# Cross-attention and routed experts: load order, weight parts of the prologue, and where the causal mask is added

### Which function is being tuned?

```python
x = x + xattn(ctx, ctx, layernorm(x), mask, W_merge, b_merge)
h = layernorm(x)
rw = gating(h, sim_matrix, gates)                  # (b, t, 16) softmax over open experts
q = einsum('bte,bted->btd', rw, einsum('btc,ecd->bted', h, q_proj))   # k, v alike, d = 64
scores = einsum('bqd,bkd->bqk', q, k) / 8
scores = where(causal, scores, -inf)
attn = einsum('bqk,bkd->bqd', softmax(scores), v)
mixed = attn[:, :, None, :] * rw[..., None]
x = x + einsum('bted,edc->btc', mixed, o_proj)
```

### What does the change do?

- SyncE: the load of the next merge block, asked for in slots 17, 19, 21 and 23, is issued ahead of the x2 store, the context loads and the x loads of the slot, behind them before.
- Tile 5's cross-attention score (the first one inside the slots) is computed in whole float32 from the loaded tile, without high and low copies, as those of tiles 0 to 4 are.
- ScalarE and VectorE split the weight parts and make the gate bias at other places of the prologue; all of ScalarE's parts are now ahead of the slots.
- The causal mask stays a float32 tile of its own. VectorE adds it to the diagonal block in the score bank ahead of the row maximum; the matmul and the two float32r copies for it are gone.

```diff
-W_AHEAD = 6
+WHOLE = 6
...
+                        if qkv and k in G_AT:
+                            n = TILES * b + G_AT[k] + 1
+                            if live(n, N_TILES - TILES):
+                                load_merge(n, (G_AT[k] + 1) % TILES)
                         if prepare and g == SUM_SLOT + 1:
                             keep_x2(t + 1)
...
-                        if qkv and k in G_AT:
-                            n = TILES * b + G_AT[k] + 1
-                            if live(n, N_TILES - TILES):
-                                load_merge(n, (G_AT[k] + 1) % TILES)
...
-                    if n == 2:
+                    if n == TILES - 1:
                         pool.wait_ge(sim_floored, 1)
...
# ScalarE, prologue
-                w_high(1)
-                w_high(2)
+                for g in range(1, 5):
+                    w_high(g)
                 copy_rows(0)
+                w_high(5)
+                w_high(6)
                 slice_high(1)
-                for g in range(3, W_AHEAD):
-                    w_high(g)
+                w_high(7)
...
-                        if qkv and is_first(b) and k + W_AHEAD < PAIRS:
-                            w_high(k + W_AHEAD)
...
-                            act.activation(ident_r[:], ident[:], ACT.Copy).then_inc(const_ready, 1)
-                            act.activation(causal_r[:], causal_f, ACT.Copy).then_inc(const_ready, 1)
...
-                        if cross and g == X1_HIGH_SLOT:
+                        if cross and g == X1_HIGH_SLOT and not is_whole(t1):
                             turned_high(t1, p1)
...
# VectorE, prologue
                 x1_low(3, 3, 1)
+                dve.wait_ge(gate_e_made, 1)
+                link(dve.tensor_scalar(gate_e, gate_e, 1.0, None, ALU.add))
+                link(dve.reciprocal(gate_e, gate_e))
+                link(dve.tensor_scalar(neg_sig[:], gate_e, -1.0, None, ALU.mult))
+                low_ctx()
+                slice_low(0)
+                dve.wait_ge(ld_x[TILES], 32)
+                x1_moments(TILES, 0, x_first[TILES])
                 dve.wait_ge(sim_rooted, 1)
                 for c in range(KC):
                     last = dve.tensor_tensor(sim_f[:, c, :], sim_f[:, c, :], sim_rn, ALU.mult)
                 last.then_inc(sim_normed, 1)
-                low_ctx()
-                slice_low(0)
-                dve.wait_ge(ld_x[TILES], 32)
-                x1_moments(TILES, 0, x_first[TILES])
                 G_low(0)
+                w_low(0, 0)
                 x2_moved = add_x2(None)
                 row_stats(x2_moved)
-                w_low(0, 0)
                 dve.wait_ge(sim_hi, 1)
                 dve.tensor_tensor(simn[1], sim_f, simn[0].bitcast(F32), ALU.subtract).then_inc(sim_lo, 1)
+                w_low(0, 1)
                 normalise(0, 0)
-                w_low(0, 1)
+                w_low(1)
                 low_rows(0)
-                w_low(1)
-                dve.wait_ge(gate_e_made, 1)
-                link(dve.tensor_scalar(gate_e, gate_e, 1.0, None, ALU.add))
-                link(dve.reciprocal(gate_e, gate_e))
-                link(dve.tensor_scalar(neg_sig[:], gate_e, -1.0, None, ALU.mult))
                 w_low(2)
+                w_low(3)
                 slice_low(1)
-                w_low(3)
...
# VectorE, scores
                             dve.wait_ge(scored, TILES * ab + i + 1)
+                            own_block = score_bank(i, ab)[:, i * P:(i + 1) * P]
+                            link(dve.tensor_tensor(own_block, own_block, causal[:], ALU.add))
                             link(dve.tensor_reduce(neg_mx[i % 2][:, 0:1], score_bank(i, ab)[:, 0:(i + 1) * P], AX.X, ALU.max,
                                                    negate=True))
...
# TensorE
                         if cross and g == X1_SCORE_SLOT:
-                            x1_score(t + X1_LEAD, (j + 1) % 2)
+                            if is_whole(t + X1_LEAD):
+                                x1_whole_score(t + X1_LEAD)
+                            else:
+                                x1_score(t + X1_LEAD, (j + 1) % 2)
...
                             pe.matmul(bank[:, cols], q, qkT[:, 1, cols], start=True, stop=False, skip_group_check=True)
-                            pe.matmul(bank[:, i * P:(i + 1) * P], ident_r[:], causal_r[:], start=False, stop=False,
-                                      skip_group_check=True)
                             last = pe.matmul(bank[:, cols], q, kT_lo[:, cols], start=False, stop=True,
                                              skip_group_check=True)
```

More of the change, by code:

```diff
@@ L180, in cross_attention_then_experts_kernel @@
         ident = sb("ident", [P, P])
-        ident_r = sb("ident_r", [P, P], F32R)
-        causal_r = sb("causal_r", [P, P], F32R)
+        causal = sb("causal", [P, P])
         rev = sb("rev", [P, E])
@@ L248, in cross_attention_then_experts_kernel @@
         sim_ss, sim_rn, gate_e, half_e = [scratch[0][:, (2 * KC + n) * E:(2 * KC + n + 1) * E] for n in range(4)]
-        ones_f, causal_f = scratch[1][:, 0:P], scratch[1][:, P:2 * P]
+        ones_f, causal_f = scratch[1][:, 0:P], causal[:]
         ctx_f = [spread[:, 4 + 2 * n:6 + 2 * n, :].rearrange("p a l -> p (a l)")[:, 0:KC * CP].rearrange(
@@ L268, in cross_attention_then_experts_kernel @@
         pool_init, dve_init = sem("pool_init"), sem("dve_init")
-        const_ready = sem("const_ready")
         gate_e_made = sem("gate_e_made")
@@ L308, in cross_attention_then_experts_kernel @@
         own_done = sem("own_done")
-        MOVES, HIS, OWN_STEPS = 24, 14, 4 * (3 + 5) + 4
+        MOVES, HIS, OWN_STEPS = 24, 14, 4 * (3 + 5) + 8
         LOOP = B - 4
@@ L334, in live, with is_whole @@
             return not isinstance(n, int) or n < limit_n
+        def is_whole(t1):
+            return isinstance(t1, int) and t1 < WHOLE
         def job_lists(k, b, qkv, lead):
@@ L788, in body @@
                         t1, p1, q1 = t + X1_LEAD, (j + 1) % 2, (j + 1) % TILES
-                        if qkv and is_first(b) and k + W_AHEAD < PAIRS:
-                            w_high(k + W_AHEAD)
                         if qkv and is_first(b) and k == SCORE_4_SLOT:
                             moves.step()
-                        if qkv and is_first(b) and k == PAIRS:
-                            act.wait_ge(pool_init, 7)
-                            act.activation(ident_r[:], ident[:], ACT.Copy).then_inc(const_ready, 1)
-                            act.activation(causal_r[:], causal_f, ACT.Copy).then_inc(const_ready, 1)
                         if qkv and is_first(b) and k in WO_AT:
@@ L898, in turned_low @@
                 def turned_low(t1, p):
-                    dve.wait_ge(xt_hi, t1 - X1_LEAD + 1)
+                    dve.wait_ge(xt_hi, t1 - WHOLE + 1)
                     dve.tensor_tensor(hT[p][1][:], XT[p][:], hT[p][0][:].bitcast(F32), ALU.subtract).then_inc(xt_lo, 1)
@@ L920, in x1_limit @@
                     bank = psT[moves.bank()]
-                    if isinstance(t1, int) and t1 < X1_LEAD:
+                    if is_whole(t1):
                         dve.wait_ge(x1_scale_ready, t1 + 1)
@@ L1146, in body @@
                             dve.wait_ge(scored, TILES * ab + i + 1)
+                            if is_first(ab) and i == 0:
+                                dve.wait_ge(pool_init, 7)
+                            own_block = score_bank(i, ab)[:, i * P:(i + 1) * P]
+                            link(dve.tensor_tensor(own_block, own_block, causal[:], ALU.add))
                             link(dve.tensor_reduce(neg_mx[i % 2][:, 0:1], score_bank(i, ab)[:, 0:(i + 1) * P], AX.X, ALU.max,
@@ L1249, in x1_score @@
                 def x1_score(t1, p):
-                    bank = next_bank(xt_lo, t1 - X1_LEAD + 1, has_high=False)
+                    bank = next_bank(xt_lo, t1 - WHOLE + 1, has_high=False)
                     for c in range(KC):
@@ L1260, in x1_whole_score @@
                 def x1_whole_score(n):
-                    bank = next_bank(ld_xt[n], 16, has_high=False)
+                    if n < X1_LEAD:
+                        bank = next_bank(ld_xt[n], 16, has_high=False)
+                        tile = xt_first[n]
+                    else:
+                        bank = next_bank(xt_in, 16 * (n - X1_LEAD + 1), has_high=False)
+                        tile = XT[1][:]
                     if n == 0:
@@ L1267, in x1_whole_score @@
                     for c in range(KC):
-                        last = pe.matmul(bank[:, 0:C], xt_first[n][:, c * P:(c + 1) * P], ctx_f[n // TILES][:, c, 0:C],
+                        last = pe.matmul(bank[:, 0:C], tile[:, c * P:(c + 1) * P], ctx_f[n // TILES][:, c, 0:C],
                                          start=(c == 0), stop=(c == KC - 1))
@@ L1377, in body @@
                             pe.wait_ge(moved_lo, qk_moved[i])
-                            if is_first(ab) and i == 0:
-                                pe.wait_ge(const_ready, 2)
```

### Where does the old version spend its time?

One profiled execution on the slowest core, in us unless ns is written; L12 is line 12 of the kernel. 1 busy time (PEld: TensorE's weight loads), 2 busy tenths in 40 slices (PEclk: granted clock), 3 DMA queues, 4 the chain that ended last, 5 costly groups with the idle time before them and its releaser, 6 DMA issues.

```text
span 896.2 us, 15900 instructions
## 1 busy us (share of the span) xinstructions
PE 871.1 (97%) x4872; PEld 814.1 (91%) x4872; DVE 637.3 (71%) x1946; ACT 225.0 (25%) x567; POOL 127.2 (14%) x335
## 2 busy tenths in 40 slices
PE   6689999999999999999999999999999999999998
PEld 5689999999999999999999999999999999999996
DVE  6888868777586786767768577775767667576674
ACT  5522322213131222213212132221322112121131
POOL 5121111211011110111102011110111201011100
PEclk9799999999999999999999999999999999999999
DMA  9736415054141531425214351224415152131302
GB/s 320 288 121 167 151 51 142 27 154 129 49 132 39 164 107 61 120 59 176 84 62 120 99 166 53 86 84 130 150 38 148 35 136 92 35 98 36 97 25 94
DMA packets 68194, 96.96 MB, mean 108 GB/s; under 512 B 10905, under 2 KB 34105, under 8 KB 67874
## 3 DMA queue, kind: packets, MB, share of 16 engines
q1 hardware_dynamic: 59106, 86.79, 31.6%
q10 hardware_dynamic: 9024, 9.44, 4.5%
HBM read 77.07 MB, written 19.14 MB: 107 GB/s over the span
## 4 chain that ended last, share of the span: by engine, by line
issue 68%; PE 16%; POOLq 10%; POOL 3%; DMA 1%; DVE 1%; SPq 0%; DVEq 0%; ACT 0%; ACTq 0%
PE psQ L1328 9%; POOLq L616 2%; POOLq L596 2%; POOLq L619 2%; PE psM L1429 2%; PE psO L1429 2%; PE psQ L1429 1%; POOL limit L599 1%; POOLq L598 1%; POOLq L613 1%; POOLq L621 1%; POOL pow_out L622 1%; POOL pow_tmp L612 1%; DMA MASK<-in_mask 1%; DMA merge_lo<-merge_scratch 0%
## 5 line engine op out<-in xcount | busy, mean ns | idle before, releaser
L1328 PE MATMUL psQ<-Wqkv_hi,hT_hi 128*128 128x384 f32 (+1 forms) x1024 | 351.7, 343 | 1.8 <-DVE hT_lo L893 1.4
L1328 PE MATMUL psQ<-Wqkv_hi,hT_lo 128*128 128x384 f32 (+1 forms) x1024 | 347.3, 339 | 0.0
L1328 PE MATMUL psQ<-Wqkv_lo,hT_hi 128*128 128x384 f32 (+1 forms) x1024 | 347.2, 339 | 0.0
L1030 DVE SCALAR_TENSOR_TENSOR acc<-psQ,RW,acc 128x192 f32<-128x192 f32 x448 | 164.7, 411 | 116.5 <-PE psQ L1328 114.3
L1328 PEld LDWEIGHTS psQ<-Wqkv_hi,hT_hi 128*128 128x128 f32 x1024 | 193.7, 189 | 8.1 <-DVE hT_lo L893 1.8
L1328 PEld LDWEIGHTS psQ<-Wqkv_lo,hT_hi 128*128 128x128 f32 x1024 | 193.9, 189 | 4.6
L1328 PEld LDWEIGHTS psQ<-Wqkv_hi,hT_lo 128*128 128x128 f32 x1024 | 193.3, 189 | 0.0
L611 POOL TENSOR_TENSOR pow_tmp<-b_mv,eps 128x1 f32<-128x1 f32 x32 | 8.1, 254 | 670.5 <-DVE b_mv L983 670.5
L849 ACT ACTIVATE mixedT_hi<-spread 128x512 fp32r<-128x512 f32 x64 | 40.5, 632 | 189.2 <-DVE spread L1204 144.1
L1429 PE MATMUL psO<-Wo_hi,mixedT_hi 128*128 128x512 f32 x120 | 51.6, 430 | 0.2 <-DVE mixedT_lo L1192 0.2
L1429 PE MATMUL psO<-Wo_hi,mixedT_lo 128*128 128x512 f32 x120 | 47.2, 393 | 0.0
(11 more groups left out here) (206 smaller groups left out, 1305.3 us busy)
## 6 DMA issues: line engine op xcount, KB each, us to landing
X<-in_x SPq DMA_DIRECT2D x32, 256.0 KB, 2.7
x_scratch<-X SPq DMA_DIRECT2D x32, 256.0 KB, 2.0
spread<-gates_scratch ACTq DMA_DIRECT2D x16, 512.0 KB, 6.9
resid<-x_scratch SPq DMA_DIRECT2D x32, 256.0 KB, 4.4
out<-resid SPq DMA_DIRECT2D x32, 256.0 KB, 2.4
merge_hi<-merge_scratch SPq DMA_DIRECT2D x28, 256.0 KB, 2.9
merge_lo<-merge_scratch SPq DMA_DIRECT2D x28, 256.0 KB, 3.5
spread<-gates_scratch SPq DMA_DIRECT2D x14, 512.0 KB, 6.8
```

What stands on the lines that cost most here:

```text
L1030: dve.scalar_tensor_tensor(out=acc[e][:], in0=src, scalar=w, in1=acc[e][:], op0=ALU.mult, op1=ALU.add).then_inc(expert_added, 1)
L1328: last = pe.matmul(psQ[g % 4][:, 0:first_col(g) + PW], a[:, c * P:(c + 1) * P], w[:, c, E + g * PW - first_col(g):E + (g + 1) * PW], start ...
```

### How long did it take before?

| | before |
|---|---|
| median of 3 runs | 899.1 us (898.63 to 899.4) |
| profiled execution, its own time | 897.96 us |
| its span | 896.2 us |
| TensorE busy | 871.1 us, 97% |
| VectorE busy | 637.3 us, 71% |
| ScalarE busy | 225.0 us, 25% |
| mean granted TensorE clock | 0.992 |
| DMA | 96.96 MB, mean 108 GB/s |

### Did it help?

About level: a run takes 0.43% less time than it did.

The kernel after the change takes 894.04 us (median of 7 runs, 893.61 to 897.02), the kernel before 898.85 us (median of 7). The ratio is 0.9957, 95% interval 0.9943 to 0.9970: about 3.9 us faster. The means of the runs are 3.9 us apart too, the medians 4.8: three of the seven runs of the kernel after took longer than the rest. The forecast was 8.8 us (899.1 to 890.3). The profiled execution of the kernel after took 895.87 us, near the upper end of its runs, with a span of 893.6 us and a mean clock of 0.990; that of before had 896.2 us and 0.992. So the two traces show 2.6 us of difference.

A forecast was written before the change was run, and what follows sets the result against it. TensorE was taken to bound the kernel where most of it runs. Gains of 3.2, 2.9 and 4 us less 0.4 summed to 9.7 us; with a little held back, 890.3 us was forecast, between 887.3 and 895.5.

The forecast's parts named there:

- the mask's part: Causal mask moved from TensorE's matmul to additions on VectorE: 3.2 us of matmuls less a 0.4 us charge, 2.8 us gained.
- the merge loads': Third merge block of a batch, loaded about a microsecond earlier, ahead of the x2 store: seven waits close, 2.9 us.
- the prologue's: New order before the steady part: TensorE's waits of 1.7 and 1.5 us close, clock gives perhaps 1; counted as 4 us.
- TensorE bounds the kernel: From 60 us on TensorE is nearly always busy, so only matmuls that leave, waits that close and the clock count.
- 32 matmuls at 0.1 us: Causal matmuls in the score groups leave TensorE, each taken at 0.1 us with its weight load: 3.2 us gained.
- only 0.4 us in the last batch is charged: VectorE's 32 added additions use idle time in the steady part; only the last batch's scores-to-values chain loses, 0.4 us.
- The other side that the prediction named: Each VectorE addition delays a transpose TensorE stands for: 32 times 0.4 us, 13 us, ending near 902.5 us; slower given 0.04.

### Why was the prediction wrong in size?

The main cause of the outcome is that the causal mask, moved to VectorE, cost TensorE more in waits than it gave back in matmuls: 5.1 us against 3.5 us in the traces of before and after. The change as a whole is 3.9 us faster (ratio 0.9957, 0.9943 to 0.9970); with the mask of all blocks put back into TensorE's matmul the same kernel is 1.4 us faster still (0.9941, 0.9928 to 0.9954, which just overlaps), and with only the third and fourth block of each batch put back it takes 889.82 us (0.9917, 0.9904 to 0.9930, clear of it). The prediction had the mask's part at 2.8 us of gain, the merge loads' at 2.9 and the prologue's at 4. So of the 5.8 us by which its sum of 9.7 was too large, some 4.2 lie in the mask and most of the rest in the prologue.

- **TensorE bounds the kernel, and only matmuls taken away, waits closed and the clock count.** Right: from the second H on every step of more than 0.35 us in the lead of one trace over the other lies at a wait or a stretch at the lower clock, and the small ones of 0.11 us at the matmuls that are gone.
- **32 matmuls at 0.1 us give 3.2 us.** Right. Each score group became 0.11 us shorter, 3.5 us in all. The Trainium skill, TensorE: Matmul & The Clock Gate, section "Part 1: The HAM clock gate", has 55.6 ns from start to start for 128 columns at the full clock. The trace agrees in places, with 0.06 us between the causal matmul and the next one, but nearly twice that came back with each one removed. That its weight load, which left too, makes up the rest is likely and not shown by a run of its own.
- **The merge loads go earlier by about a microsecond and close seven waits of 0.4 us, 2.9 us.** Right in the waits closed and in the size. They go 1.8 us earlier, not one, counted from the start of the product before, and the change made alone is 2.7 us faster by the ratio (0.9970, 0.9955 to 0.9985). In the traces of before and after it is more, 4.1 us: each of six starts gains 0.5 to 0.9 us where the wait was listed with 0.3 to 0.7.
- **The prologue's new order closes waits of 1.7 and 1.5 us and raises the clock, 4 us.** Too large. VectorE did write the normalised rows H of the second tile 3.3 us earlier, and the waits for the expert sums and X2 closed. But TensorE had come 4.7 us ahead by then, so that its wait for the second H did not close but grew from 1.5 to 2.9 us; and in the profiled execution some 6 us at the lower clock followed (0.50 from 53 to 56 us) against some 3 before, which took 2.6 us of the lead again. The part alone is 2.3 us faster (0.9974, 0.9962 to 0.9986). The prediction counted two closed waits in one chain as if the second did not depend on how far TensorE had got ahead. And not all that the whole-precision score saves VectorE came out in front: it was 3.4 us ahead at 47.02 us, and the copy and the addition saved behind that (at 54.10 and 54.41 us before) brought H no further forward, since shortly ahead of H VectorE stands 0.95 us for a limit that GpSimd makes (0.46 us in the kernel before).
- **VectorE gains 32 additions "of about 0.3 us plus a wait for each. It has idle time in the steady part", so only 0.4 us in the last batch is charged.** This is the step that failed. The additions take 0.29 us as said, and the wait in the tail costs the 0.4 us as said. But the idle time is an average: VectorE is 71% busy over the span and 89% busy in the eleven microseconds at the start of a batch in which two score blocks, the sums of X2 and the moments of the next rows all come before H. There two additions moved H and the low rows back against TensorE, whose starts fell back by 0.4 to 0.9 us a batch, 4.3 us in all; two waits in later slots cost 0.4 us each, one of them in the tail. So the term put at 0.4 us measured 5.1 us.
- **The other side that the prediction named** (each addition delays a transpose, 902.5 us) was the right mechanism at the wrong dose: not 32 places, but the two loaded slots of each batch. Nor did its size hold for the mask alone: 13 us of delays less 3.2 us of matmuls are 9.8 us, and that kernel takes 5.2 us more (903.21 against 898.05 us). That 903.21 lies near 902.5 is chance.

The mask's part doesn't simply add to the others. The merge loads and the prologue do: alone they give 2.7 and 2.3 us, together, with the mask left in the matmul, 5.3. The mask costs 5.2 us when it alone is moved, and 1.4 us on top of the other two, which gives the 3.9 us of the whole. The spans say 4.5 and 2.5 us, and what lies between these is about what the merge products lose (2.1 us): with the old order of loads the additions also delay the store of X2 and with it the merge loads behind it (waits of 5.1 instead of 2.9 us). With the merge loads first that chain is cut. In the timed runs 3.8 us lie between the two costs of the mask; the 1.8 us more are not explained, and each of the ratios is uncertain by more than 1 us either way.

What stays open is what decides whether the clock falls. With TensorE kept busy through the idle stretch by 15 matmuls of no use, one profile is 2.6 us shorter by the clock, while the medians differ by 0.4 us: three of seven runs of the kernel after had a mean clock of 0.990 and took some 2 us more than the other four, and no run of the filled kernel had. The same idle stretch is in the profiles of three other variants, followed by a lower clock for a shorter time in two and by the full clock in one.

### What carries over to other kernels?

Work moved from a full engine to one "with idle time" is priced at the slot where it lands: take the receiving engine's busy share in that stretch, and ask what the bounding engine takes from it next. Here the same move was worth 16 additions and not 32: the scores of a batch's first two blocks fall into its own slots 18 and 20, where VectorE has room once no load of a merge block hangs on it, those of the last two into slots 2 and 4 of the next batch, where it has not. And a wait that closes in a chain only lets the engine run to the next link of the same chain; count the gain at the last link, not at the first. Here 4.7 us ahead became 3.3 at that link.

### What did the runs show of the hardware?

The granted clock after an idle stretch of TensorE differs from run to run. With 2.7 to 3.1 us of idleness before the second H it fell to the lower level (0.50, which is 1.2 GHz of 2.4) for some 6 us in the profile of the kernel after (0.50 and 0.52 in the two windows from 53 to 59 us), for less in two variants (0.53 and 0.91 with the prologue's new order alone, 0.76 and 0.67 with the mask put back in the matmul), and stayed at 1.00 with half of the mask put back. With the stretch filled by matmuls it stayed at 1.00 too. In the kernel before it was 0.55 from 50 to 53 us, behind a wait of 1.7 us for X2 that ended at 47.89 us. The kernel after shows a spread of 893.61 to 897.02 us, the filled one 892.42 to 894.02. The Trainium skill, TensorE: Matmul & The Clock Gate, section "Part 1: The HAM clock gate", says that it is activity that releases the throttle and that the point at which it changes varies between runs of one kernel. The filled stretch agrees with the first; with the second agree the seven runs of the kernel after, whose mean clocks go from 0.990 to 0.994.

At the lower clock the 384-column matmuls start 0.32 us apart, at the full one 0.17. A wait of TensorE in a dense stream costs more than its listed idle time: in the kernel before a wait listed with 0.42 us (203.31 us in the trace) held the following work back by 0.66 us against the kernel after.
